# A gated attention block with routed experts: moments, first route weights and second tangent in another order at the end of the attention

**Profiler page.** One profiled execution on the slowest core, in us unless ns is written; L12 is line 12 of the kernel. 1 busy time (PEld: TensorE's weight loads), 2 busy tenths in 40 slices (PEclk: granted clock), 3 DMA queues, 4 the chain that ended last, 5 costly groups with the idle time before them and its releaser, 6 DMA issues.

```text
span 453.6 us, 8799 instructions
## 1 busy us (share of the span) xinstructions
PE 445.1 (98%) x2856; PEld 354.8 (78%) x2856; DVE 362.1 (80%) x729; ACT 359.4 (79%) x742; POOL 70.2 (15%) x109
## 2 busy tenths in 40 slices
PE   8999999999999999999999999999999999999996
PEld 6666777778787888788878887888788878888885
DVE  6998989887978688868876888688768876887776
ACT  5777877696969779877987798779887888788883
POOL 7939884323000000000000000000000000000000
PEclk9999999999999999999999999999999999999999
DMA  6690000130021101300120022002200310023001
GB/s 168 194 206 15 1 10 10 61 129 3 0 93 30 66 1 36 153 0 1 72 117 1 1 80 108 0 2 100 88 0 1 135 53 1 0 95 117 25 0 46
DMA packets 12892, 25.18 MB, mean 56 GB/s; under 512 B 4615, under 2 KB 8496, under 8 KB 10800
## 3 DMA queue, kind: packets, MB, share of 16 engines
q1 hardware_dynamic: 9408, 22.23, 14.0%
q0 software_dynamic: 2784, 2.18, 2.6%
q10 hardware_dynamic: 656, 0.23, 0.2%
HBM read 22.82 MB, written 1.18 MB: 53 GB/s over the span
## 4 chain that ended last, share of the span: by engine, by line
PE 91%; DVE 4%; issue 2%; ACT 1%; DMA 1%; POOL 0%; SPq 0%; POOLq 0%; DVEq 0%
PE ps L1419 13%; PE ps L1421 13%; PE ps L1420 13%; PE ps L1408 12%; PE ps L1407 12%; PE ps L1406 12%; PE ps L1286 4%; PE ps L1308 2%; PE ps L1272 2%; PE ps L1314 2%; DVE least L899 1%; DMA x_sb<-in_x_dram 1%; PE ps L1373 1%; ACT g_sb L808 1%; PE ps L1321 1%
## 5 line engine op out<-in xcount | busy, mean ns | idle before, releaser
L955 DVE TENSOR_TENSOR h_lo<-g_sb,h_hi 128x512 fp32r<-128x512 f32 x256 | 169.9, 687 | 70.7 <-ACT h_hi L815 70.6
L808 ACT ACTIVATE g_sb<-ps,cols 128x512 f32<-128x512 f32 x256 | 174.4, 694 | 36.0 <-PE ps L1408 35.5
L815 ACT ACTIVATE h_hi<-g_sb 128x512 fp32r<-128x512 f32 x256 | 155.9, 640 | 0.0
L1419 PE MATMUL ps<-h_hi,w_hi 128*128 128x512 f32 x252 | 101.0, 401 | 0.1
L1406 PE MATMUL ps<-x_hi,w_hi 128*128 128x512 f32 x256 | 99.8, 390 | 0.0
L1408 PE MATMUL ps<-x_hi,w_lo 128*128 128x512 f32 x256 | 99.6, 389 | 0.0
L1407 PE MATMUL ps<-x_lo,w_hi 128*128 128x512 f32 x256 | 99.6, 389 | 0.0
L1421 PE MATMUL ps<-h_hi,w_lo 128*128 128x512 f32 x252 | 98.4, 390 | 0.0
L1420 PE MATMUL ps<-h_lo,w_hi 128*128 128x512 f32 x252 | 98.1, 389 | 0.0
L1419 PEld LDWEIGHTS ps<-h_hi,w_hi 128*128 128x128 f32 x252 | 47.3, 188 | 13.1 <-issue 2.7
L1408 PEld LDWEIGHTS ps<-x_hi,w_lo 128*128 128x128 f32 x256 | 48.1, 188 | 10.0
(11 more groups left out here) (126 smaller groups left out, 376.7 us busy)
## 6 DMA issues: line engine op xcount, KB each, us to landing
cwb_even<-cw_rows SPq DMA_DIRECT2D x8, 1024.0 KB, 5.4
cwb_odd<-cw_rows SPq DMA_DIRECT2D x8, 1024.0 KB, 4.7
w_hi<-in_L_ffn_W_dram POOLq DMA_DIRECT2D x2, 1024.0 KB, 10.3
w_in<-in_L_ffn_W_dram SPq DMA_DIRECT2D x1, 1024.0 KB, 5.4
x_sb<-in_x_dram SPq DMA_DIRECT2D x3, 256.0 KB, 5.3
out_dram<-xn SPq DMA_DIRECT2D x3, 256.0 KB, 2.5
ctxT<-in_ctx_dram SPq DMA_DIRECT2D x3, 115.5 KB, 5.1
v_st<-v_sb SPq DMA_DIRECT2D x14, 19.2 KB
```

Source lines behind the costliest of these rows:

```text
L808: nc.scalar.activation(g_sb[:, k, :], ps[:, k, :], ACT.Gelu_apprx_tanh, bias=b1_c[:, e * NF + k:e * NF + k + 1]).then_inc(gelu_done, 1)
L815: nc.scalar.activation(h_hi[:, u % 2, k, :], g_sb[:, k, :], ACT.Copy).then_inc(hi_done, 1)
L955: nc.vector.tensor_tensor(h_lo[:, u % 2, k, :], g_sb[:, k, :], h_hi[:, u % 2, k, :].bitcast(F32), ALU.subtract).then_inc(lo_done, 1)
L1419: mm(yb, w2_hi[:, w], hh, start=k == 0, stop=False)
```

**Old kernel.**

| | before |
|---|---|
| median of 3 runs | 455.94 us (455.54 to 456.27) |
| profiled execution, own time | 455.4 us |
| span of the profiled execution | 453.6 us |
| TensorE matmul busy | 445.1 us (98%) |
| TensorE weight load busy | 354.8 us (78%) |
| VectorE busy | 362.1 us (80%) |
| ScalarE busy | 359.4 us (79%) |
| GpSimd busy | 70.2 us (15%) |
| TensorE clock granted | full in all 40 slices |

**Computes.**

```python
def block(x, ctx, g_xattn, g_ffn, ...):          # x: 16 x 128 x 128, ctx: 16 x 77 x 96
    x = x + tanh(g_xattn) * cross_attention(layernorm(x), ctx)    # 16 heads of 8
    return x + tanh(g_ffn) * experts(layernorm(x))

def experts(x):                                  # 2048 tokens of 128
    cur = x
    for r in range(4):                           # rounds
        logits = cur @ Wg[r] + bg[r]             # 4 experts
        vals, idx = top_k(logits, 2)
        w = softmax(vals)
        cw = sum(one_hot(idx, 4) * w[..., None], axis=1)
        h = gelu(einsum('nh,ehf->enf', cur, W1) + b1)
        y = einsum('enf,efh->enh', h, W2) + b2
        cur = cur + einsum('ne,enh->nh', cw, y)
    return cur
```

**Patch.** In the last slot VectorE computes the moments of the third chunk before it ranks the first logits, and adds the residual of batch 13 right behind the first weights, ahead of the second router. TensorE transposes the first route weights after two of the four blocks of the first `up`, and the second ones behind the transposes of the third chunk; the banks are given in that order. ScalarE takes the first tangent behind the last exponential, moves the first weights between the first two activations, and takes the second tangent behind the second activation.

```diff
--- before.py
+++ after.py
@@ -286,7 +286,6 @@
 
         XT_AT = (10, 13)
         LG_AT = (13, 15)
-        CWT0_AT = 15
         ROUTER_SLOT = 15
         K_AT = {8: 3}
         V_AT = {10: 3}
@@ -320,14 +319,13 @@
                 next_job(("K", K_AT[b]), "act")
             if b in V_AT:
                 next_job(("V", V_AT[b]), "act")
-            if b == CWT0_AT:
-                next_job(("CWT", 0), "cwT")
             if b == 0:
                 job(("V", 2), "dve", 7)
                 job(("K", 2), "dve", 6)
                 last_early.update({6: ("K", 2), 7: ("V", 2)})
+        next_job(("CWT", 0), "cwT")
+        next_job(("XT", 2), "act")
         next_job(("CWT", 1), "cwT")
-        next_job(("XT", 2), "act")
         reads(("K", 0), "act")
         reads(("XN", "a"), "act")
         reads(("Q", "a"), "act")
@@ -784,9 +782,6 @@
                 exponentials(b, 1)
                 if b in XT_AT:
                     move_cur(XT_AT.index(b))
-                if b == CWT0_AT:
-                    gate(0)
-                    move_cwT(0)
                 if b in XN_AT:
                     move_xn(XN_AT[b])
                 if b in BUSY and b + 1 < B:
@@ -794,12 +789,12 @@
                 if b in Q_AT:
                     stage_q(Q_AT[b])
                 exponentials(b, 0)
+                if b == ROUTER_SLOT:
+                    gate(0)
                 if b in V_AT:
                     move_v(V_AT[b])
                 if b in K_AT:
                     move_k(K_AT[b])
-            gate(1)
-
             def gelu(u, k):
                 act.wait_ge(w1_done, NF * u + k + 1)
                 if u >= 1:
@@ -825,7 +820,9 @@
                 high(u, 3)
 
             gelu(0, 0)
+            move_cwT(0)
             gelu(0, 1)
+            gate(1)
             high(0, 0)
             gelu(0, 2)
             high(0, 1)
@@ -1127,12 +1124,12 @@
                     smallest(b + 1, 0)
                 if b + 1 < B:
                     subtract(b + 1)
-                if b == ROUTER_SLOT:
-                    router(0, ("ranks",))
                 if b in MOMENTS:
                     moments(*MOMENTS[b])
                 if b == ROUTER_SLOT:
+                    router(0, ("ranks",))
                     weights(0)
+                    add_residual(B - 3)
                 if b in NORMALISE:
                     normalise(NORMALISE[b])
                 if b == 0:
@@ -1158,7 +1155,6 @@
                     nc.vector.tensor_copy(wg_w[:, :, 0:E], wg_in[:, :, :]).then_inc(wg_split, 1)
             invert_sums(B - 2)
             normalise_o(B - 2)
-            add_residual(B - 3)
             weights(1)
             invert_sums(B - 1)
             normalise_o(B - 1)
@@ -1394,12 +1390,12 @@
                 tr(CWT(q), cw[:, 0:n, :, :].rearrange("p i e t -> p (i e t)"),
                    ident[:, :]).then_inc(job_mm if q < 2 else cwT_done, 1)
 
-            def up(u):
+            def up(u, blocks=range(NF)):
 
                 e, i = u % E, u // E
                 c = i % NC
                 pe.wait_ge(x_split, i + 1)
-                for k in range(NF):
+                for k in blocks:
                     w = slice(e * F + k * P, e * F + (k + 1) * P)
                     if u >= 1:
                         pe.wait_ge(gelu_done, NF * (u - 1) + k + 1)
@@ -1496,19 +1492,19 @@
                     project_v(V_AT[b])
                 if b >= 1:
                     weigh_values(b - 1)
-                if b == CWT0_AT:
-                    transpose_weights(0)
                 if b == 0:
                     project_v(2)
                     project_k(2)
             pe.wait_ge(w_split, 16)
             for h in range(2):
                 pe.wait_ge(below_done[h], B)
-            up(0)
+            up(0, range(0, 2))
+            transpose_weights(0)
+            up(0, range(2, NF))
             weigh_values(B - 1)
-            transpose_weights(1)
             project_o(B - 2)
             transpose_x(2)
+            transpose_weights(1)
             for u in range(UNITS):
                 i = u // E
                 if u + 1 < UNITS:
```

**Effect.** Run time stayed within half a per cent, down by 0.29%.

| | before | changed |
|---|---|---|
| median | 455.96 us (14 runs, 455.07 to 456.44) | 454.52 us (14 runs, 454.17 to 455.10) |
| ratio to before, 95% interval | | 0.9971 (0.9963 to 0.9978), 1.3 us less |
| span of the profiled execution | 453.6 us | 452.7 us |
| TensorE busy, span less busy | 445.1 us, 8.5 us | 444.5 us, 8.2 us |
| TensorE matmul busy from 82 to 98 us | 15.07 us | 16.00 us |

What follows compares the result with a forecast made beforehand. TensorE alone was taken to set the end, so its three handover waits were summed: 0.56 + 0.25 + about 0.2 is 1.0 us, with hidden issue time about 1.1 us. Forecast 454.8 us, between 453.9 and 455.8.

Steps and rivals of the forecast that it cites:

- The expert stage hands an earlier start on to the end: Expert stage: only TensorE sets the end, its 252 matmuls waiting 0.1 us in all; an earlier start shifts the end equally.
- TensorE's first wait: Before the transpose of the first route weights: 0.56 us idle until VectorE has read the second logits; the change removes it.
- its second: Before the last weighing of values: TensorE idle 0.25 us for the residual of batch 13; the change removes it.
- a little more: Issue time that the busy rows hide, taking the 1.0 us sum to about 1.1 us.
- VectorE pays with a later second router: Moments (about 1.3 us) and residual (0.34 us) move; second router ends 0.7 us later, near 88.2, without harm.
- ScalarE's table load begins near 85.4 us: On ScalarE, table load and first activations, held until the second tangent at 87.56, can begin near 85.4.
- its last copy of the attention: On ScalarE, the attention's last copy, at 93.62 before, comes about 1.5 us earlier.
- TensorE's third wait: First down product: weight load held 0.55 us by the third low part, 0.12 to 0.3 us lost; shrinks or goes.
- The sum as a sum of waits: Gain at the attention's handover as TensorE's three waits added: 0.56 + 0.25 + about 0.2 is 1.0 us.
- The strongest way to a loss: Second tangent waits on the later router, holds high and low parts; TensorE waits over 1 us in first down: 456.3 us.

**Why the prediction was right.**

The prediction was 454.8 us, 1.1 us less than before; measured are 454.52 us, ratio 0.9971 (0.9963 to 0.9978), 1.3 us less (1.44 us by the medians). The main cause of the outcome: TensorE's waits where the attention hands over to the experts are gone. From the row sums of batch 14 (the last batch but one) to its third `up` product TensorE takes 11.97 us instead of 13.27, and the 1.30 us is passed to the end whole.

- **The expert stage hands an earlier start on to the end.** Right. The 252 matmuls that open the blocks of `down` waited 0.1 us in all before and 0.0 after. From the start of the third `up` to the end of the execution it took 357.83 to 357.87 us in eight traces (before, changed, and six variants with single parts moved), while the handover took from 11.97 to 14.20 us. In the seven that differ from before, the difference of the handover's length stands within 0.15 us of that of the medians: -1.30 for -1.44 us (the change itself) at one end, +0.93 for +0.90 us (second tangent put back) at the other.
- **TensorE's first wait (0.56 us, ahead of the transpose of the first route weights) is gone, and its second (0.25 us, ahead of the last weighing, for the residual of batch 13).** Right, and somewhat small: the two stretches together are 1.00 us shorter. In the rows a matmul of `up` is 0.39 us long though the next begins 0.23 us after it, since its end is modelled; so the idle time shown leaves out some of what TensorE could have issued, and from start to start it is seen. The prediction had left room for this ("a little more").
- **VectorE pays with a later second router, near 88.2 us, which hurts nobody.** Right: it ended at 88.3 us, with the lag of 0.47 us between the two traces taken off, ScalarE waited 0.34 us for it at the second tangent, and TensorE had no wait from it. The same delay is harmless only because ScalarE had two of its activations done by then. With the second tangent put back ahead of them ScalarE stood idle 3.06 us and the kernel took 456.67 us against 455.77, slower than before.
- **ScalarE's table load begins near 85.4 us, and its last copy of the attention comes about 1.5 us earlier.** Right: 85.3 us, and 1.7 us earlier.
- **TensorE's third wait, for the third low part in the first `down`, is worth about 0.2 us.** The term was half of what it measured: the two stretches before and behind the start of that third block are 0.39 us shorter (0.28 and 0.11).
- **Not foreseen:** 0.10 us lost between the last weighing and the second `up` product. It isn't that TensorE now arrives just as VectorE ends batch 14 (89.98 us, with the next matmul at 90.08): with the residual alone put back, batch 14 ended at 89.90 and the second weights at 90.46, the same matmul began at 91.79, and the stretch was 2.28 us all the same; so it was with the transpose alone put back. In these three kernels TensorE transposes the second weights as the last work ahead of that `up`; with the old order it was 2.18 us, both before and with the transpose of the first weights moved alone. (With the residual moved too it was 2.30 us, but there GpSimd's normalising of the third chunk ended only at 90.40, just ahead of TensorE's transposes of it at 90.55.) So the new order on TensorE is the likely cause; that isn't shown, as no run put it back alone. And the prediction counted the early moments as a part of the price only. Put back, they cost 0.1 us in the trace (GpSimd's normalising of the third chunk then ends at 90.16 us and TensorE's transposes of it begin at 90.31), and nothing that the times could tell: 454.68 us, ratio 0.9973.
- **The sum as a sum of waits.** The total was right, but the terms aren't worth their own waits one by one, as a reader of that sum may think. The move of the transpose alone, in the kernel before, takes away the 0.56 us wait and gave nothing (ratio 0.9997, 0.9988 to 1.0006), since the residual that follows was not ready: that wait grew from 0.25 to 0.97 us. With transpose and residual moved and the tangent left in place the kernel was 0.4 us slower than before (ratio 1.0010). From the other end, in the changed kernel, taking back the residual alone or the transpose alone each lost the whole gain (ratios 1.0000 and 0.9998). So transpose, residual and second tangent are one change: any two of them gave nothing or less. The residual alone, the tangent alone, and the rest of the change (the first tangent and the move of the first weights on ScalarE, the order of the banks) weren't run by themselves.

The strongest way to a loss, that the second tangent in the middle of the activations holds the high and low parts, didn't come: the tangent held the first high part for the 0.34 us of its own wait (it began at 88.83, the high part at 88.95), and the first low part began on VectorE at 91.41 only, behind VectorE's own work.

The order matters so much because each engine takes its instructions in turn: each of these waits was ended by an instruction that had stood behind others on its engine. The Trainium skill says the same of the engines (TensorE: Matmul & The Clock Gate, section "Architectural detail: the array is 16× 32×32, not 1× 128×128"): ScalarE and VectorE are strictly first in, first out, and TensorE alone pulls weight loads ahead. The rows agree: with the second tangent put back, ScalarE idled 3.06 us, until 88.43, though TensorE was through with all four blocks of the first `up`, whose activations stood behind that tangent, and began its next work at 88.20.

**What to carry to other kernels.**

When one engine waits several times within a few microseconds, look who ends each wait. If they are different chains, a move that frees one will show nothing by itself, and that isn't proof that it is useless: here the transpose alone gave nothing (+0.07 us), transpose and residual cost 0.4 us, and the whole change took 1.3 us off. Work such moves out together, from the time at which every chain would next be wanted, and test them by taking single ones back from the whole. And measure a wait from start to start of the waiting engine's instructions, since rows with modelled ends hide part of it (1.00 us here, where the idle column had 0.81).

**What the runs showed of the hardware.**

ScalarE's table load isn't held by the wait of the activation behind it. With the moments back behind the ranking, the load ran from 84.45 to 85.73, directly behind the first tangent, and the activation began at 86.33, after 0.60 us of waiting for TensorE. So where the tangent ahead of it ends early enough, the 1.28 us of the load hide in a wait. The load takes what the Trainium skill says (ScalarE: Activation LUTs, section "What ACT_TABLE_LOAD costs"), about 1283 ns. That section adds a drain of about 1380 ns for each switch, 2.66 us in all; by it, as an estimate, the activation in the kernel before would have begun at 90.45 us. But it began at 89.09, 1.30 us after the load's start at 87.79 and 1.31 us after the tangent's end at 87.78:

```profile
87.56 0.22 ACT L741 ACTIVATE th<-half_d 128x16 f32<-128x16 f32 x1 [0.84 <-DVE half_d L1033]
87.79 1.28 ACT L808 ACT_TABLE_LOAD   x1
89.09 1.27 ACT L808 ACTIVATE g_sb<-ps,cols 128x512 f32<-128x512 f32 x2
```

Here the measurement decides: no drain was seen.
